# Attention with 16 heads: the front work of the later token groups moved off VectorE, and 32 products of constants on TensorE

## The diff under test

For the token groups 1 to 3, the copy of 768 columns from PSUM is done by ScalarE in `squares`, instead of VectorE. The Newton step of the inverse root and the multiplication by it move from VectorE to GpSimd (`norms` and the step "n"); VectorE keeps the reciprocal, which now comes after its fourth "K" copy, and the zeroing of an accumulator bank, also put there. The copies of group 0, its split and all the sums of squares stay on VectorE. TensorE waits for ScalarE's copies where it waited for VectorE's, waits for the last evicted transpose before `project(4)`, and runs four products of constants into a free bank after each of `project(4)` to `project(7)` and 16 more before the first transposes of q and k. Nothing reads these products. In `stage_order` the assumed costs are changed to match, so the list of events is a different one.

```diff
-    V_SPARE, FIRST = 1.2, 3.0
+    V_SPARE, FIRST = 1.2, 0.0
-    rows, pe, dve, act, pool, packed = [0.0, 0.0], 0.0, 0.0, 0.0, 0.0, 128
+    rows, pe, dve, act, pool, packed = [0.0, 0.0], 0.0, 0.0, 0.0, 8.0, 128
-    work = [(g, step) for g in (1, 2, 3) for step in ("k", "add", "q", "c1", "s1", "c2", "s2")]
-    cost = {"k": 1.27, "add": 1.27, "q": 1.27, "c1": 1.6, "s1": 2.45, "c2": 1.6, "s2": 2.45, "t": 1.3}
+    work = [(1, "r")] + [(g, step) for g in (1, 2, 3) for step in ("n", "k", "add", "q", "c1", "s1", "c2", "s2")]
+    cost = {"r": 4.0, "n": 2.4, "k": 1.27, "add": 1.27, "q": 1.27, "c1": 1.04, "s1": 2.13, "c2": 1.04, "s2": 2.13, "t": 1.3}
...
-                dve = max(dve, end) + 1.07
+                dve = max(dve, end) + 0.7
                 filled.append(dve + SEM)
+                dve += 3.0 if nt == 7 else 0.0
...
+            def norms():
+                rn_, nt, ms = mrn[:, 1:], mnt[:, 1:], mss[:, 1:]
+                pool.wait_ge(s_m_recip, 1)
+                nc.gpsimd.tensor_tensor(nt, rn_, rn_, ALU.mult).then_inc(s_m_newton, 1)
...
+                nc.gpsimd.tensor_tensor(nt, nt, ms, ALU.mult).then_inc(s_m_newton, 1)
...
+                nc.gpsimd.tensor_scalar(nt, nt, -0.5, 1.5, ALU.mult, ALU.add).then_inc(s_m_newton, 1)
...
+                nc.gpsimd.tensor_tensor(rn_, rn_, nt, ALU.mult).then_inc(s_m_newton, 1)
...
-                if step == "k":
+                if step == "r":
+                    norms()
+                elif step == "n":
+                    pool.wait_ge(s_m_newton, 4)
+                    v = mqkg[:, g, :, 0:2 * SW].rearrange("p t (h d) -> p t h d", d=HD)
+                    r = mrn[:, g].rearrange("p (t h) -> p t h", t=G)
+                    nc.gpsimd.tensor_tensor(v, v, r.unsqueeze(3).to_broadcast([P, G, 2 * MH, HD]), ALU.mult).then_inc(s_m_normed, 1)
+                elif step == "k":
...
                 sc.activation(msq[:, g % 2, t:t + 2], banks[:, b:b + 2, 0:2 * SW], ACT.Square)
+                if u > 1:
+                    sc.copy(mqkg[:, g, t:t + 2], banks[:, b:b + 2, 0:3 * SW])
...
-                qkg_copy(4)
-                qkg_copy(5)
-                mean_square(2)
+                mean_square(1)
...
             mean_square(0)
-            qkg_copy(2)
             inverse(0, 1, 1)
             normalise(0)
-            qkg_copy(3)
-            mean_square(1)
             parts0()
-            qkg_copy(6)
-            qkg_copy(7)
+            mean_square(2)
             mean_square(3)
-            ve.memset(psum[BC], 0.0).then_inc(s_c_zero, 1)
-            inverse(1, NG, 2)
-            for g in range(1, NG):
-                normalise(g)
...
+                    if n == G - 1:
+                        dve.wait_ge(s_m_sd, 2)
+                        ve.reciprocal(mrn[:, 1:], msd[:, 1:]).then_inc(s_m_recip, 1)
+                        ve.memset(psum[BC], 0.0).then_inc(s_c_zero, 1)
...
-                if u > 2:
+                if 2 < u < 5:
                     pe.wait_ge(s_m_qkg, u - 2)
+                if u > 4:
+                    pe.wait_ge(s_m_sq, u - 2)
...
+            def busy(n):
+                for i in range(n):
+                    te.matmul(psum[1], identb[:], masks[:, 0:4].rearrange("p n c -> p (n c)"), start=True, stop=True)
...
+            pe.wait_ge(s_m_yTev, NG)
             for u in range(4, 8):
                 project(u)
-            pe.wait_ge(s_m_yTev, NG)
-            pe.wait_ge(s_m_qkg, 2 * NG)
+                busy(4)
+            pe.wait_ge(s_m_sq, 2 * NG)
+            busy(16)
+            pe.wait_ge(s_m_qkg, 2)
```

More of the change, by code:

```diff
@@ L298, in macaron_kernel @@
         s_m_k0 = sem("m_k0")
+        s_m_recip = sem("m_recip")
+        s_m_newton = sem("m_newton")
         s_stk_zero = sem("stk_zero")
@@ L643, in _ @@
             add_rope(0)
+            def norms():
+                rn_, nt, ms = mrn[:, 1:], mnt[:, 1:], mss[:, 1:]
+                pool.wait_ge(s_m_recip, 1)
+                nc.gpsimd.tensor_tensor(nt, rn_, rn_, ALU.mult).then_inc(s_m_newton, 1)
+                pool.wait_ge(s_m_newton, 1)
+                nc.gpsimd.tensor_tensor(nt, nt, ms, ALU.mult).then_inc(s_m_newton, 1)
+                pool.wait_ge(s_m_newton, 2)
+                nc.gpsimd.tensor_scalar(nt, nt, -0.5, 1.5, ALU.mult, ALU.add).then_inc(s_m_newton, 1)
+                pool.wait_ge(s_m_newton, 3)
+                nc.gpsimd.tensor_tensor(rn_, rn_, nt, ALU.mult).then_inc(s_m_newton, 1)
             def side(g, step):
```

## The computation

```python
# x: (1, 2048, 128) after a layer norm; 16 heads of 8
xh = x.reshape(b, t, 16, 8).transpose(0, 2, 1, 3)
q_c = (xh @ W_DQ.T) @ W_UQ.T
kv = (xh @ W_DKV.T) @ W_UKV.T
k_c, v_c = kv[..., :8], kv[..., 8:]
q_n = q_c * rsqrt(mean(q_c ** 2) + EPS) * q_norm_w     # over the 8 of a head
k_n = k_c * rsqrt(mean(k_c ** 2) + EPS) * k_norm_w
q = concat([q_n, q_n @ W_QR.T]);  k = concat([k_n, xh @ W_KR.T])
scores = (q @ k.T) * 8 ** -0.5 + causal
out = softmax(scores) @ v_c @ W_O.T
x = x + out.transpose(0, 2, 1, 3).reshape(b, t, d)
```

## The kernel as it stood

| | before |
|---|---|
| median of 3 runs | 1361.05 us (1360.94 to 1361.13) |
| profiled execution, own time | 1358.24 us |
| profiled execution, span | 1356.5 us |
| PE busy | 1204.8 us (89%) |
| DVE busy | 1152.2 us (85%) |
| ACT busy | 994.3 us (73%) |
| POOL busy | 652.9 us (48%) |
| mean granted TensorE clock | 0.951 |

### Profiler output for the unedited kernel

One profiled execution on the slowest core, in us unless ns is written; L12 is line 12 of the kernel. 1 busy time (PEld: TensorE's weight loads), 2 busy tenths in 40 slices (PEclk: granted clock), 3 DMA queues, 4 the chain that ended last, 5 costly groups with the idle time before them and its releaser, 6 DMA issues. The chain is left out here.

```text
span 1356.5 us, 27499 instructions
## 1 busy us (share of the span) xinstructions
PE 1204.8 (89%) x9402; PEld 721.0 (53%) x9402; DVE 1152.2 (85%) x2249; ACT 994.3 (73%) x2717; POOL 652.9 (48%) x796
## 2 busy tenths in 40 slices
PE   3999998999996679898999999986899989899998
PEld 2667665676764354333333333321667666676765
DVE  7999987999977869689889999843899987999985
ACT  2889864999961555885878778884789883899972
POOL 4767644677634057321011332234767652777641
PEclk9999999999998768898999999996899999999999
DMA  7000000000000000000000100000000000000001
GB/s 227 1 2 2 1 1 1 1 2 1 1 1 5 1 2 2 1 2 1 1 2 1 64 2 2 2 2 1 1 1 1 2 1 1 1 1 1 2 2 31
DMA packets 12113, 12.90 MB, mean 10 GB/s; under 512 B 3133, under 2 KB 11175, under 8 KB 11719
## 3 DMA queue, kind: packets, MB, share of 16 engines
q1 hardware_dynamic: 11911, 11.02, 2.5%
q0 software_dynamic: 64, 0.13, 0.1%
HBM read 9.90 MB, written 1.05 MB: 8 GB/s over the span
## 5 line engine op out<-in xcount | busy, mean ns | idle before, releaser
L1247 DVE TENSOR_REDUCE arena<-banks 128x1 f32<-128x512 f32 (+3 forms) x640 | 344.0, 603 | 52.4 <-PE banks L1556 28.8
L918 ACT ACTIVATE arena<-banks 128x512 f32<-128x512 f32 (+3 forms) x640 | 294.1, 543 | 76.4 <-PE banks L1584 75.6
L574 POOL TENSOR_TENSOR arena<-arena,nhalf 128x16 f32<-128x16 f32 x64 | 187.4, 2928 | 5.3
L748 ACT ACTIVATE arena<-banks,arena 128x128 f32<-128x128 f32 x512 | 180.2, 378 | 12.2 <-DVE arena L1011 10.7
L1556 PE MATMUL banks<-arena 64*128 64x512 bf16 (+3 forms) x640 | 175.0, 371 | 11.3 <-DVE arena L1247 4.2
L1584 PE MATMUL banks<-arena 64*128 64x512 bf16 (+3 forms) x640 | 169.6, 363 | 17.2 <-DMA arena<-arena 9.4
L567 POOL TENSOR_TENSOR arena<-arena 128x512 f32<-128x512 f32 x64 | 82.0, 1281 | 190.7 <-DVE arena L984 190.7
L685 POOL TENSOR_SCALAR_AFFINE_SELECT arena<-arena 128x128 f32<-128x128 f32 x256 | 70.8, 294 | 210.2 <-ACT arena L918 206.3
L1600 PE MATMUL banks<-arena 128*16 128x512 f32 (+3 forms) x1280 | 152.6, 549 | 2.0 <-POOL arena L685 1.6
L1305 PEld LDWEIGHTS banks<-arena 128*128 128x128 f32 x1024 | 138.1, 195 | 4.8
L1305 PE MATMUL banks<-arena 128*128 128x128 f32 x1024 | 138.5, 278 | 0.0
(11 more groups left out here) (179 smaller groups left out, 2496.1 us busy)
## 6 DMA issues: line engine op xcount, KB each, us to landing
arena<-c_rot SPq DMA_DIRECT2D x1, 2048.0 KB, 8.6
wqkv<-L_ffn_wqkv SPq DMA_DIRECT2D x2, 768.0 KB, 6.8
arena<-c_rot SPq DMA_DIRECT2D x1, 1536.0 KB, 8.6
xm<-L_attn_x SPq DMA_DIRECT2D x2, 512.0 KB, 4.8
arena<-arena SPq DMA_DIRECT2D x64, 3.0 KB
out<-xm SPq DMA_DIRECT2D x4, 256.0 KB, 2.3
w<-L_ffn_w SPq DMA_DIRECT2D x2, 341.0 KB
arena<-c_rot SPq DMA_DIRECT2D x1, 512.0 KB, 5.6
```

Of the source, the lines that this page charges most:

```text
L574: nc.gpsimd.tensor_tensor(rn[:, i % 2], ss[:, i % 2], nhalf[:, 0:16], ALU.pow).then_inc(s_qk_rnorm, 1)
L748: last = sc.activation(prob[:, w, p, :], psum[5 + w][:, p * P:(p + 1) * P], ACT.Exp, bias=nm[:, w, p:p + 1], accum_out=sm[:, w, p:p + 1])
L918: sc.activation(pb[:, n % 8, 0:w], psum[psB[n % 3]][:, 0:w], ACT.Exp).then_inc(s_b_exp, 1)
L1247: ve.tensor_reduce(mpart[:, 4 * CH[ch][0] + h, k, c:c + 1], psum[ring_bank[ev, n]][:, 0:w], AX.X, ALU.max).then_inc(s_a_max, 1)
```

## Expected

VectorE was taken to set the pace at the front of the stage. Maxima 5 us earlier, and perhaps a microsecond or two from the clock, led to 1361 minus 6, about 1355 us, range 1348.5 to 1361.5 us.

## On the chip

The edit cost 1.4% of the run time.

The changed kernel takes 1379.75 us (median of 4 runs, 1378.77 to 1380.3), against 1360.99 us for the kernel before in the same comparison: 18.8 us slower, a ratio of 1.0137 (95% interval 1.0122 to 1.0152).

The account below looks back on a forecast made before the run.

Parts of the forecast that it names:

- the front: Start of the stage: group 0's stack ends at 468.5 us, one later; maxima begin about 476 us, 5 us earlier.
- group 1's chain ends near 494 us: GpSimd's new chain for group 1 after the reciprocal: about 18 to 20 us, ending roughly where it did before.
- the prediction's rival: Group 1's GpSimd chain ends 7 us later and the new order leaves TensorE waiting: 1365 us; slower had 0.13.
- most of the gain should reach the end: After the front, the work is the same in another order, so most of the gain lasts: about 1355 us.
- The sum 1361 minus 6: Whole kernel: the time before less the gain expected to reach the end, giving about 1355 us.
- a microsecond or two more: TensorE's products of constants may keep the clock up, granted at 0.50 around 495 to 500 us, for that gain.

## Afterwards

### Why the prediction was wrong

The prediction was 1355 us with a range of 1348.5 to 1361.5, and 0.72 for faster; the kernel took 1379.75 us.

**The main cause.** The new costs in `stage_order` moved the GpSimd steps of token group 1 behind all selections of the first three chunks in the fixed list of events. Their stack was finished at 529.3 us instead of 493.0, and VectorE found no row maximum to take from 501.5 to 534.4 us. With only this order put into the kernel before, and no work moved, the time went from 1359.39 to 1383.08 us; with the early order put back into the changed kernel, it came down to 1363.19 us, against 1359.39 us for the kernel before.

**Right: the front.** It was said that the stack of group 0 would be a microsecond later and the first maxima 5 us earlier, at about 476 us. The stack's end was 2.4 us later and the maxima began at 477.47 us, 3.9 us earlier than the 481.37 us of the kernel before. With the order put right they began at 476.32 us, and without the products as well at 476.01 us.

**Wrong: "group 1's chain ends near 494 us".** This is the step that failed. It was said that GpSimd's steps for group 1 would take 18 to 20 us in all after VectorE's reciprocal; they were summed as if they ran one after the other. The steps are short indeed: 0.51 to 0.99 us for 384 columns, 1.27 for 512, 1.04 to 2.12 for 1024. With all of them put together in the list (and no products) the stack was finished at 497.4 us, some 3 us after the 494 that were said. But GpSimd works its list in order, and between the multiplication by the inverse root and the first weighting the new list put the selections, which wait for exponentials: the multiplication ended at 487.5 us and the weighting began at 517.71 us. The list of events was named in the prediction's rival (a chain 7 us late, and a new order that leaves TensorE waiting, 1365 us), so the way was seen; its size was off, 36 us of delay for the chain instead of 7, since the prediction put no wait for exponentials between the steps. The lines that move it stand in the diff: a GpSimd modelled as busy for 8 us more, two steps more, and an unchanged rule that a step waits until the modelled GpSimd is idle.

The elementwise work is slower on GpSimd than it was on VectorE: 0.82 and twice 0.99 us against 0.56 us for the products of the Newton step with 384 columns, and 1.96 against 1.22 us (VectorE's undisturbed time for one group) for the multiplication by the inverse root. The Trainium skill says as much in "GPSIMD Engine Reference", section "4.1 Engine selection": about twice as slow with two inputs. The traces agree in the main, at 1.5 to 1.8 times. But the price of the steps is some 2 us here (0.26 and twice 0.43 for the products, 0.15 for the step with a constant, 0.74 for the multiplication); the place in the list alone cost 23.7 us.

**Wrong as well: "most of the gain should reach the end".** The sum 1361 minus 6 kept as much as the whole 5 us of the front and one more. With group 1's steps early in the list and no products the maxima began 5.4 us earlier and the kernel took 1360.29 us, a ratio of 1.0002 (0.9984 to 1.0019) to the kernel before. With group 1's steps in one piece its stack was ready 6.4 us earlier still, and the ratio was 0.9999 (0.9986 to 1.0013): the exponentials ahead of group 1's tiles in the list had moved back by 3.9 us. So with group 1 early, the lead at the front was not a gain of the stage. In the profiled executions most of it was gone by the end of the third chunk's maxima (1.2 us left of 5.6). It was 4.7 us again at the fifth's, and then became a lag of 1.1 us past two stretches, near 603 and 757 us, in which TensorE's granted clock fell to 0.50 and VectorE waited for it; the clock of the kernel before stayed at 1.00 there. Why it fell is open. With group 1 late the lead did reach the end: in that order the moved work without the products took 1375.84 us, against 1383.08 us for the kernel before with the order alone changed.

**The products: "a microsecond or two more".** They did hold the clock at the front. In the window from 460 to 475 us the granted clock was 1.00 (2.4 GHz) in the changed kernel and 0.77 on average without its products. But from 480 to 495 us it was 0.50 (1.2 GHz) in both, and the products stand in TensorE's order ahead of the next projection: the changed kernel projected every 2.58 us with them and every 1.72 us without. These are the two kernels, the first with the products (length, busy us and number of PE, PEld, DVE, ACT, POOL, then granted clock, DMA share and GB/s):

```profile
460.00:475.00 15.00, 12.65 (x107) 7.20 (x105) 6.15 (x9) 12.05 (x24) 0.00 (x0) 1.00 0.01 2
475.00:480.00 5.00, 2.25 (x22) 1.32 (x23) 4.84 (x11) 0.00 (x0) 2.70 (x4) 0.72 0.00 0
480.00:495.00 15.00, 12.61 (x99) 7.23 (x97) 12.36 (x32) 4.25 (x8) 5.79 (x16) 0.50 0.01 2
```

```profile
460.00:475.00 15.00, 7.50 (x78) 6.52 (x76) 7.55 (x10) 11.04 (x22) 0.00 (x0) 0.77 0.01 2
475.00:480.00 5.00, 2.98 (x26) 1.65 (x27) 4.84 (x13) 0.00 (x0) 3.32 (x4) 0.55 0.00 0
480.00:495.00 15.00, 12.60 (x101) 7.57 (x101) 12.35 (x32) 4.96 (x9) 5.70 (x17) 0.50 0.01 2
```

Without them the kernels took 2.9 us less with the early order (1360.29 against 1363.19 us); the intervals overlap, so the sign is likely and not proved. The Trainium skill, "TensorE: Matmul & The Clock Gate", section "What's actually happening", says that the default state is throttled and that activity releases the throttle; the two windows from 460 to 475 us agree. The high clock was gone by 480 us, when VectorE had just begun the row maxima; from there to 490 us VectorE was busy for 9.77 of 10 us and set the pace, at the same low clock with the products and without.

### What to carry to other kernels

Where engines follow an order that a cost model works out beforehand, a change of the model's numbers is a change of the program: print the new list and look for the step that moved, before adding up durations. A chain of short steps on an in-order engine is as long as what the list puts between its steps. And products that only hold TensorE's clock stand in its order like all others: here the next projection came every 2.58 us instead of 1.72, and the clock was down at 0.50 again from 480 us.

### What the runs showed of the hardware

VectorE's three multiplications of the later groups took 4.56 us in the kernel before, where GpSimd weighted group 1 at the same time, and 3.50 us in the same kernel with group 1's GpSimd steps put late in the list, where GpSimd was idle. GpSimd's weighting took 2.18 us in the first case, and 1.27 us undisturbed. GpSimd's timeline in the kernel before, where VectorE's multiplications end at 477.32 us, and then VectorE's with the late order:

```profile
474.07 2.18 POOL L632 TENSOR_TENSOR arena<-arena 128x512 f32<-128x512 f32 x1 [17.55 <-DVE arena L1204]
...
478.42 1.27 POOL L632 TENSOR_TENSOR arena<-arena 128x512 f32<-128x512 f32 x1
```

```profile
472.91 3.50 DVE L1206 TENSOR_TENSOR arena<-arena 128x1024 f32<-128x1024 f32 x3
```

In both kernels these operations read two SBUF tensors. "GPSIMD Engine Reference" of the Trainium skill, section "1. Specifications", names such operations as the ones where the two engines contend for their shared SBUF interfaces; the rows agree, with 1.06 us for VectorE and 0.91 us for GpSimd.
